# Later placement of the next batch's front work in a selective-scan layer, with its own pair of three-part buffers

## The chip, the cores and the metric

The kernel runs on one core of a Trainium2 chip. The metric is the device time of one execution in microseconds (us). TensorE is PE in the rows, VectorE is DVE, ScalarE is ACT, GpSimd is POOL, SyncE's queue of transfers is SPq.

## The reference, cut to what matters

Six layers run one after the other on x of shape (8, 512, 128): routed feed-forward, attention, routed feed-forward, routed attention with 16 experts, selective scan, routed attention again. The change touches the fifth alone:

```python
x, res = split(inputs @ W_in)                     # 256 channels each
x = silu(conv4(x) + b_conv)                       # depthwise, 4 taps
delta, B, C = split(inputs @ W_x, [64, 80])       # 64, 16 and 16 wide
delta = softplus(delta @ W_dt + b_dt)
h = exp(delta * A) * h + (delta * x * B)          # along 512 positions, 256 channels, 16 states
y = sum_over_states(h * C) + x * D
out = (y * silu(res)) @ W_out + b_out
```

## The kernel before, in words

The scan layer goes over 8 batches. A batch has 32 units: 16 states times 2 halves of 128 channels, each unit being a tile of 128 channels by 512 positions. Every engine has its own instruction list, written out over one clock `SCAN_CLOCK`. One tick of it is called a slot here; batch b owns slots 32b to 32b+31, and "slot 5" below means the sixth slot of a batch's period. Slots are only places in a list: an engine waits at a semaphore, never for a slot. The clock of an engine's list and the time at which it gets there can therefore differ from one engine to the next.

The main work of unit k is as follows. GpSimd makes `dB` (du times B, line 603) three slots ahead. ScalarE makes the decay, exp(dt*A), into one of two PSUM banks (line 861). It may start that for unit k+2 only when the scan of unit k has ended. VectorE scans (line 1574) and, one slot later, multiplies the state by C (line 1566); for the states in `ON_POOL` (2, 5, 8, 11, 14) GpSimd does that product (line 612). TensorE spreads row C of a state over 128 partitions into one of two PSUM banks (`spread_C`, line 1206; in odd slots, one slot ahead of the state's first unit, and only after VectorE's products two such states back) and adds the product into the batch's sum by a matmul with the identity (`sum_of`, line 1218), three slots after the unit, or six for a product of GpSimd. The sums of units 0 to 3 all stand in slot 7, because the bank is first emptied by the batch before (`back`, line 1554, slots 4 and 5) and then started by `skip_u` (line 1213, slots 5 and 6).

In between lies the `front` of the next batch, a generator on each engine that is advanced at fixed slots (`on_clock`). Its offsets count from the start of the period before its own batch, so a front begins at negative offsets, which are the last slots of the period before that. Its chain is: norm (VectorE), rstd (GpSimd), nmr (VectorE), xn (ScalarE), transposes xT (TensorE), xpad (ScalarE), first half of conv0 and dlt (TensorE), three copies of dlt (ScalarE: the first 16-bit part of B and C into `bcT3`, delta, and B and C for the transfer to memory), second half of conv0, two residual parts (TensorE and ScalarE), conv1, z0 and z1 with their softplus (ScalarE loads another function table for it), and res0 and res1 with their tanh. Steps of a front come last in their slot, after the sums and after `spread_C`.

The three-part tile `bcT3` is what `spread_C` reads. Before, it is one of three tiles shared with the routed layers; the copy for batch b waits for the last spread of batch b-3.

The lists of SyncE hold the transfer of B and C to memory (`bc_to_dram`) and the broadcasts back (`widen_B`, `widen_C`), in the same clock.

Of the kernel before, what the change touches and what calls it, by code (L numbers as in the profile page):

```python
# [25 lines left out]
NB = 8  # L26
# [98 lines left out]
ON_POOL = (2, 5, 8, 11, 14)  # L125
HRING = 8
DRING = 6
FRONT7 = {"xT": -11, "dlt": -8, "conv0": -7, "conv1": 2, "z0": 9, "z1": 12, "res0": 15, "res1": 17}
OUT7 = 7
FRONT_IN = {"xT": 7, "dlt": 7, "conv0": 2, "conv1": 2, "z0": 2, "z1": 7, "res0": 2, "res1": 7, "out": 7}  # L130
SCAN_CLOCK = range(-UNITS - 16, ALL + 12)


def on_pool(k):
# [75 lines left out]
def macaron(nc, x, wl, phase, WqT, bq, WkT, bk, Wv, bv, WoT, bo, gateT, expT, W_in, K_conv, b_conv, W_x,  # L210
            W_dt, b_dt, A_log, D, W_out, b_out, sim, gates, wqkv, wo2, out):
    with ExitStack() as ctx:
        def sb(name, shape, dt=F32):
            return ctx.enter_context(nc.sbuf_tensor(name, shape, dt))
# [106 lines left out]
        dt_ = [sb(f"dt{i}", [P, NH, L]) for i in range(2)]  # L321
        du = [sb(f"du{i}", [P, NH, L]) for i in range(2)]
        less = sb("less", [64, 32], BF16)
        Bs = prob + prT
        dB = [both[:, i, :] for i in range(DRING)]
        hc = [both[:, DRING + i, :] for i in range(HRING)]
# [6 lines left out]
        bc_dram = nc.dram_tensor("bc_dram", [NB, 2 * NS, L], F32).ap()  # L333
        bc_rows = xnT[0][0:2 * NS, :]
        hs = [sb(f"hs{i}", [P, L]) for i in range(HRING - RING)] + xe
        bcT3 = wT3
        Cs = [at2[:], qk_sb[:].rearrange("p j c -> p (j c)")]
        xn_odd = prob[0][:].rearrange("p (j c) -> p j c", j=NT)
        bias_rest, bias_part, bias_own = (t[0:3, 0:P + DI] for t in (az, ez, lz))
# [95 lines left out]
        def _(sp):  # L435
# [52 lines left out]

            def scan():
                for U in SCAN_CLOCK:  # L490
                    if (U + 4) % UNITS == 0 and 0 <= (U + 4) // UNITS + 1 < NB:
                        bc_to_dram((U + 4) // UNITS + 1)
                    if U % 2 and 0 <= (U + 9) // 2 < NB * NS:
                        widen_B((U + 9) // 2)
                    if U % 2 == 0 and 0 <= (U + 6) // 2 < NB * NS and (U + 6) // 2 % NS in ON_POOL:
                        widen_C((U + 6) // 2)
# [33 lines left out]
        def _(pool):  # L530
# [52 lines left out]
            def scan(layer):  # L583
                def front(b):
                    pool.wait_ge(xn_made, seen(NT * (layer * NB + b)))
                    rstd_of(layer * NB + b)
                    yield

                    for h in range(NH):
                        pool.wait_ge(dt_made, seen(NH * b + h + 1))  # L590
                        pool.wait_ge(u_made, seen(NH * b + h + 1))
                        pool.tensor_tensor(du[b % 2][:, h, :], dt_[b % 2][:, h, :], u2[b % 2][:, h, :], ALU.mult).then_inc(gates_made, 1)
                        yield

                def dB_of(k):

                    b, s, h = k // UNITS, k // NH, k % NH
                    if k % UNITS < NH:
                        pool.wait_ge(gates_made, seen(NH * b + h + 1))
                    pool.wait_ge(B_in[s % RING], 16 * (s // RING + 1))  # L600
                    if k >= DRING:
                        pool.wait_ge(h_made, seen(k + 1 - DRING))
                    pool.tensor_tensor(dB[k % DRING], du[b % 2][:, h, :], Bs[s % RING][:], ALU.mult).then_inc(dB_made, 1)  # L603

                def times_C(k):

                    n = states_on_pool(k // NH)
                    pool.wait_ge(C_in[n % 2], 16 * (n // 2 + 1))
                    pool.wait_ge(h_made, seen(k + 1))
                    if k >= HRING:  # L610
                        pool.wait_ge(hc_used, seen(SUM_RANK[k - HRING]))
                    pool.tensor_tensor(hc[k % HRING], hs[k % HRING][:], Cs[n % 2], ALU.mult).then_inc(hc_pool, 1)

                steps = on_clock(front, (-15, 15, 18))
                for U in SCAN_CLOCK:
                    if 0 <= U + 3 < ALL:
                        dB_of(U + 3)
                    for k in (U - 4, U - 3):
                        if 0 <= k < ALL and on_pool(k) and U == k + 3 + k % NH:
                            times_C(k)  # L620
                    due(steps, U)
# [36 lines left out]
        def _(act):  # L658
# [141 lines left out]
            def scan(layer):  # L800
                def front(b):
                    g, par = layer * NB + b, b % 2

                    act.wait_ge(nmr_made, seen(b + 1))
                    act.wait_ge(xT_ps, seen(g))
                    for j in range(NT):
                        act.activation(xn[:, j, :], tile(b, j), ACT.Identity, bias=nmr[:, j:j + 1], scale=rstd[:, j:j + 1]).then_inc(xn_made, 1)
                    yield
                    act.wait_ge(xT_ps, seen(g + 1))
                    act.activation(xpad[:, 1:L + 1], front_bank["xT"][:], ACT.Copy).then_inc(xT_sb, 1)  # L810
                    yield
                    def tanh_u(h):
                        act.wait_ge(bank7_ps, seen(IN7[f"conv{h}", b]))
                        act.wait_ge(u_made, seen(NH * b + h))
                        act.activation(th[:], front_bank[f"conv{h}"][:], ACT.Tanh, scale=0.5).then_inc(th_made, 1)

                    if b == 0:
                        act.preload_act_table_set("exp_and_others")
                    act.wait_ge(bank7_ps, seen(IN7["dlt", b]))
                    if b >= 3:  # L820
                        act.wait_ge(C_ps, seen(states_on_dve(NS * (b - 2))))
                    act.activation(bcT3[b % 3][0:32, :], front_bank["dlt"][DR:W3, :], ACT.Copy).then_inc(bcT_sb, 1)
                    act.activation(dlt[0:DR, :], front_bank["dlt"][0:DR, :], ACT.Copy).then_inc(dlt_sb, 1)
                    if b:
                        act.wait_ge(bc_out, 16 * b)
                    act.activation(bc_rows, front_bank["dlt"][DR:W3, :], ACT.Copy).then_inc(dlt_sb, 1)
                    yield
                    tanh_u(0)
                    yield
                    for part in (1, 2):  # L830
                        act.wait_ge(part_ps, seen(2 * b + part))
                        act.activation(bcT3[b % 3][32 * part:32 * (part + 1), :], front_bank["dlt"][0:32, :], ACT.Copy).then_inc(bcT_sb, 1)
                        yield
                    tanh_u(1)
                    yield
                    act.preload_act_table_set("natural_log_exp_and_others")
                    for h in range(NH):
                        n = 2 * (NH * b + h)
                        act.wait_ge(bank7_ps, seen(IN7[f"z{h}", b]))
                        act.activation(az[:], front_bank[f"z{h}"][:], ACT.Abs).then_inc(ez_made, 1)  # L840
                        act.wait_ge(ez_made, seen(n + 1))
                        act.activation(ez[:], az[:], ACT.Exp, scale=-1.0).then_inc(ez_made, 1)
                        yield
                        act.wait_ge(ez_made, seen(n + 2))
                        act.wait_ge(dt_made, seen(NH * b + h))
                        act.activation(lz[:], ez[:], ACT.Ln, bias=1.0).then_inc(ln_made, 1)
                        yield
                    act.preload_act_table_set("exp_and_others")
                    for h in range(NH):
                        act.wait_ge(bank7_ps, seen(IN7[f"res{h}", b]))  # L850
                        act.wait_ge(g_made, seen(NH * b + h))
                        act.activation(thr[:], front_bank[f"res{h}"][:], ACT.Tanh, scale=0.5).then_inc(thr_made, 1)
                        yield
# [6 lines left out]
                        act.wait_ge(h_made, seen(k + 1 - len(decay)))  # L860
                    act.activation(decay[k % len(decay)][:], dt_[b % 2][:, h, :], ACT.Exp, scale=A[:, h, s:s + 1]).then_inc(dA_made, 1)  # L861

                steps = on_clock(front, (-13, -10, -6, -5, -2, 1, 4, 11, 12, 13, 14, 16, 19))
                for U in SCAN_CLOCK:
                    if 0 <= U + 1 < ALL:
                        decay_of(U + 1)
# [9 lines left out]
        def _(pe):  # L876
# [250 lines left out]
            def scan(layer):  # L1127
# [15 lines left out]
                def front(b):  # L1143
# [28 lines left out]
                    for part in range(2):  # L1172
                        pe.wait_ge(dlt_sb, seen(2 * (b + 1)))
                        pe.wait_ge(bcT_sb, seen(3 * b + part + 1))
                        pe.matmul(front_bank["dlt"][0:32, :], ident[0:32, 0:32], bc_rows, start=True, stop=False)
                        m = pe.matmul(front_bank["dlt"][0:32, :], less[0:32 * (part + 1), :], bcT3[b % 3][0:32 * (part + 1), :], start=False, stop=True)
                        m.then_inc(part_ps, 1)
                        yield
                    yield from conv(1)
# [20 lines left out]
                def spread_C(s):  # L1200
# [2 lines left out]
                        pe.wait_ge(bcT_sb, seen(3 * (s // NS + 1)))  # L1203
                    if d >= 2:
                        pe.wait_ge(hc_dve, seen(NH * (d - 1)))
                    pe.matmul(C_bank[d % 2][:], pick[:, NS + s % NS, :], bcT3[s // NS % 3][:], start=True, stop=True).then_inc(C_ps, 1)

                def skip_u(b, h):

# [7 lines left out]
                    pe.wait_ge(hc_pool if pool else hc_dve, seen(products(k + 1, pool)))  # L1217
                    pe.matmul(bank[4 + k % NH][:], ident[:], hc[k % HRING], start=False, stop=(SUM_RANK[k] == sums_of(k // UNITS, k % NH))).then_inc(hc_used, 1)  # L1218

                steps = on_clock(front, (-11, -9, -8, -7, -4, -1, 0, 2, 9, 12, 15, 17), back, (OUT7,))  # L1220
                for U in SCAN_CLOCK:
                    for h in range(NH):
                        if 0 <= U < ALL and U % UNITS == 5 + h:
# [15 lines left out]
        def _(dve):  # L1239
# [280 lines left out]
            def scan(layer):  # L1520
# [52 lines left out]
                        dve.wait_ge(hc_pool if pool else hc_dve, seen(products(k - HRING + 1, pool)))  # L1573
                    dve.tensor_tensor_scan(hs[k % HRING][:], decay[k % len(decay)][:], dB[k % DRING], 0.0, ALU.mult, ALU.add).then_inc(h_made, 1)  # L1574

                steps = on_clock(front, (-16, -14, -3, 6, 13, 16, 18, 20), back, (4, 5, 10))
                for U in SCAN_CLOCK:
                    if 0 <= U < ALL:
                        scan_of(U)
# [41 lines left out]
```

## Time and profile before

| what | value |
| --- | --- |
| three runs | 1596.06, 1600.58, 1601.31 us, median 1600.58 |
| the profiled execution | 1601.31 us, span from first to last instruction 1599.5 us |
| busy over the span | PE 1390.7 (87%), DVE 1144.8 (72%), ACT 529.0 (33%), POOL 531.6 (33%) |
| scan layer | 727 to 1236 us of the span |
| a broadcast of B, `prob<-bc_dram` | 3.3 us from issue to landing, the median of 64 |

The profile is of that one execution. The shares over the span are means over six layers with different limits. The scan layer is read by itself below.

### The profile page before, as it was taken

Reading aid. Unit: us, or ns where it says so; the run is one execution under the profiler, and the core shown is the slowest. Engines: PE = TensorE matmul, PEld = TensorE weight load, DVE = VectorE, ACT = ScalarE, POOL = GpSimd, SP = SyncE. Lnnn points to the kernel's source line nnn. Section 1 sums busy time; section 2 is a strip of 40 time slices with the busy share of each in tenths; the row PEclk is TensorE's granted clock in tenths of the full one; section 3 lists DMA queues with packets and bytes.
Section 4 is the critical chain, followed back from the end, with each engine's and each line's share of the span. In section 5 each row is a group of like instructions: output and inputs, shape, how many; then the busy total and the mean of one; then the engine's idle time right before and its main releaser. Section 6 shows DMA issues by size and latency. Waiting matters only on the chain.

```text
span 1599.5 us, 21272 instructions
## 1 busy us (share of the span) xinstructions
PE 1390.7 (87%) x7178; PEld 1019.3 (64%) x7178; DVE 1144.8 (72%) x2582; ACT 529.0 (33%) x1015; POOL 531.6 (33%) x446
## 2 busy tenths in 40 slices
PE   2896886599999999986988988898987689999997
PEld 2793454588899999972333333343332689999996
DVE  3786674477677777532799999999998657777753
ACT  2203443210222222214556556556542022222221
POOL 1150000000000000001798999998996000000000
PEclk9998999699999999987899999999988799999999
DMA  4560000455333333300333332332331333333330
GB/s 146 208 211 0 1 1 1 145 192 194 107 107 107 107 107 107 107 1 22 101 94 87 99 99 89 99 105 86 96 105 40 107 107 113 113 113 114 114 114 14
DMA packets 93162, 155.11 MB, mean 97 GB/s; under 512 B 11703, under 2 KB 21374, under 8 KB 92926
## 3 DMA queue, kind: packets, MB, share of 16 engines
q1 hardware_dynamic: 93054, 153.76, 30.0%
q8 instruction: 57, 0.93, 0.2%
q14 instruction: 51, 0.42, 0.1%
HBM read 150.31 MB, written 3.41 MB: 96 GB/s over the span
## 4 chain that ended last, share of the span: by engine, by line
PE 63%; DVE 15%; issue 10%; POOL 6%; ACT 3%; DMA 2%; SPq 0%; DVEq 0%; POOLq 0%; ACTq 0%
PE bank L1103 21%; PE bank L1106 7%; PE bank L1218 6%; PE bank L960 4%; POOL both L603 3%; PE bank L991 3%; PE bank L1063 2%; DVE hs L1574 2%; PE bank L1048 2%; PE bank L1115 2%; PE bank L1157 2%; PE bank L1045 2%; DVE xe L1574 2%; DVE xe L1397 2%; PE bank L1000 2%
## 5 line engine op out<-in xcount | busy, mean ns | idle before, releaser
L1103 PE MATMUL bank<-wqkv_sb,xe 128*128 128x192 f32 x2048 | 368.4, 332 | 8.2 <-DVE xe L1517 8.2
L1103 PEld LDWEIGHTS bank<-wqkv_sb,xe 128*128 128x128 f32 x2048 | 337.5, 193 | 20.0 <-DVE xe L1517 11.3
L1218 PE MATMUL bank<-both,ident 128*128 128x512 f32 x512 | 262.3, 640 | 44.6 <-DVE both L1566 44.6
L571 POOL TENSOR_TENSOR rstd<-ve,half_neg 128x4 f32<-128x4 f32 x32 | 37.9, 1184 | 728.1 <-DVE ve L1272 728.1
L861 ACT ACTIVATE bank<-dt,A 128x512 f32<-128x512 f32 x256 | 176.1, 688 | 167.5 <-DVE hs L1574 88.9
L1218 PEld LDWEIGHTS bank<-both,ident 128*128 128x128 f32 x512 | 101.8, 206 | 172.1 <-issue 104.0
L603 POOL TENSOR_TENSOR both<-du,prT 128x512 f32<-128x512 f32 x128 | 160.9, 1272 | 7.3 <-DMA prT<-bc_dram 6.8
L1574 DVE TENSOR_TENSOR_SCAN xe<-bank,both 128x512 f32<-128x512 f32 x128 | 153.7, 1209 | 11.4 <-ACT bank L861 11.4
L603 POOL TENSOR_TENSOR both<-du,prob 128x512 f32<-128x512 f32 x128 | 160.3, 1273 | 1.9 <-DVE hs L1574 1.2
L960 PE MATMUL bank<-exp_sb,xe 128*128 128x128 f32 x1024 | 130.7, 284 | 28.8 <-DVE xe L1397 28.2
L1574 DVE TENSOR_TENSOR_SCAN hs<-bank,both 128x512 f32<-128x512 f32 x128 | 153.1, 1207 | 1.2 <-ACT bank L861 1.2
L960 PEld LDWEIGHTS bank<-exp_sb,xe 128*128 128x128 f32 x1024 | 122.3, 197 | 35.5 <-DVE xe L1397 35.2
L1106 PEld LDWEIGHTS bank<-wo_sb,xe 128*128 128x128 f32 x1024 | 131.1, 193 | 4.4
L1106 PE MATMUL bank<-wo_sb,xe 128*128 128x128 f32 x1024 | 131.1, 276 | 0.0
L1517 DVE TENSOR_TENSOR xe<-at,bank 128x512 f32<-128x512 f32 x128 | 87.7, 687 | 59.1 <-PE bank L1115 59.0
L1487 DVE TENSOR_REDUCE smax<-bank 128x1 f32<-128x128 f32 (+1 forms) x64 | 31.4, 491 | 100.7 <-PE bank L1048 81.1
L1517 DVE TENSOR_TENSOR xe<-xnT,dt 128x512 f32<-128x512 f32 x128 | 85.3, 688 | 15.2 <-DMA dt<-w_rows 9.4
L780 ACT ACTIVATE prT<-bank 128x128 f32<-128x128 f32 (+1 forms) x64 | 28.0, 437 | 193.1 <-PE bank L1055 193.1
L1517 DVE TENSOR_TENSOR xe<-xnT,du 128x512 f32<-128x512 f32 x128 | 84.3, 687 | 7.6 <-PE bank L1103 6.6
L991 PE MATMUL bank<-both 128*128 128x512 f32 x128 | 63.5, 632 | 5.1 <-ACT both L730 4.7
L1157 PE MATMUL bank<-xpad,wcv 128*128 128x512 f32 x128 | 66.9, 649 | 0.0
L1566 DVE TENSOR_TENSOR both<-hs,bank 128x512 f32<-128x512 f32 x96 | 63.0, 657 | 2.2 <-issue 1.5
(256 smaller groups left out, 1978.6 us busy)
## 6 DMA issues: line engine op xcount, KB each, us to landing
dt<-w_rows SPq DMA_DIRECT2D x128, 256.0 KB, 4.1
du<-w_rows SPq DMA_DIRECT2D x128, 256.0 KB, 4.7
prob<-bc_dram SPq DMA_DIRECT2D x64, 256.0 KB, 3.3
prT<-bc_dram SPq DMA_DIRECT2D x64, 256.0 KB, 3.3
dt<-g_dram SPq DMA_DIRECT2D x32, 256.0 KB, 6.1
du<-g_dram SPq DMA_DIRECT2D x32, 256.0 KB, 6.4
g<-g_dram SPq DMA_DIRECT2D x32, 256.0 KB, 6.8
u<-g_dram SPq DMA_DIRECT2D x32, 256.0 KB, 6.7
```

The costliest lines, as they stand in the source:

```text
L571: pool.tensor_tensor(rstd[:], ve[:], half_neg[:, 0:NT], ALU.pow).then_inc(ln_rstd, 1)
L603: pool.tensor_tensor(dB[k % DRING], du[b % 2][:, h, :], Bs[s % RING][:], ALU.mult).then_inc(dB_made, 1)
L861: act.activation(decay[k % len(decay)][:], dt_[b % 2][:, h, :], ACT.Exp, scale=A[:, h, s:s + 1]).then_inc(dA_made, 1)
L960: m = pe.matmul(bank[7 - b % 2][:, j * P:(j + 1) * P], xe[u % RING][:, j * P:(j + 1) * P], exp_sb[:, e, :], start=(e == 0 and j == 0), sto ...
L991: m = pe.matmul(bank[2 + k % 2][:], feat[:, 2 + c, k * P:(k + 1) * P], feat[:, c, :], start=(c == 0), stop=(c == 1))
L1103: m = pe.matmul(bank[4 + j // 2][:, (j % 2) * 3 * HD:(j % 2 + 1) * 3 * HD], x_e, wqkv_sb[:, e, :], start=(e == 0 and j % 2 == 0), stop=(e ...
L1106: m = pe.matmul(bank[7][:, j * P:(j + 1) * P], x_e, wo2_sb[:, e - E2, :], start=(e == E2 and j == 0), stop=(e == UNIT - 1 and j == NT - 1))
L1157: m = pe.matmul(to, wcv[:, tap, h * P:(h + 1) * P], xpad[:, tap:tap + L], start=False, stop=(tap == 3))
L1218: pe.matmul(bank[4 + k % NH][:], ident[:], hc[k % HRING], start=False, stop=(SUM_RANK[k] == sums_of(k // UNITS, k % NH))).then_inc(hc_used, 1)
L1517: dve.tensor_tensor(xe[i % RING][:], xnT[b % 2][:] if e < E2 else at2[:], w, ALU.mult).then_inc(xe_made, 1)
L1566: dve.tensor_tensor(hc[k % HRING], hs[k % HRING][:], C_bank[d % 2][:], ALU.mult).then_inc(hc_dve, 1)
L1574: dve.tensor_tensor_scan(hs[k % HRING][:], decay[k % len(decay)][:], dB[k % DRING], 0.0, ALU.mult, ALU.add).then_inc(h_made, 1)
```

## The change

The steps of the front move later by up to four slots, as the lists below show (z1 on TensorE stays in slot 12); the order within each front stays. The three-part tile gets two buffers of its own, and the wait of its first copy names the last spread of batch b-2. The clock starts two slots later. SyncE's transfer of B and C stands three slots later. One transposition follows between fronts: in GpSimd's slot -12 the front's rstd now stands behind the earlier front's second du.

```diff
-FRONT7 = {"xT": -11, "dlt": -8, "conv0": -7, "conv1": 2, "z0": 9, "z1": 12, "res0": 15, "res1": 17}
+FRONT7 = {"xT": -7, "dlt": -4, "conv0": -3, "conv1": 5, "z0": 11, "z1": 12, "res0": 17, "res1": 20}
-SCAN_CLOCK = range(-UNITS - 16, ALL + 12)
+SCAN_CLOCK = range(-UNITS - 14, ALL + 12)
+        bcT3 = [sb(f"bcT3{i}", [W3, L], BF16) for i in range(2)]
-        bcT3 = wT3
 # SyncE
-                    if (U + 4) % UNITS == 0 and 0 <= (U + 4) // UNITS + 1 < NB:
-                        bc_to_dram((U + 4) // UNITS + 1)
+                    if (U + 1) % UNITS == 0 and 0 <= (U + 1) // UNITS + 1 < NB:
+                        bc_to_dram((U + 1) // UNITS + 1)
 # GpSimd: rstd, du0, du1
-                steps = on_clock(front, (-15, 15, 18))
+                steps = on_clock(front, (-12, 17, 20))
 # ScalarE, ahead of the three copies
-                    if b >= 3:
-                        act.wait_ge(C_ps, seen(states_on_dve(NS * (b - 2))))
-                    act.activation(bcT3[b % 3][0:32, :], front_bank["dlt"][DR:W3, :], ACT.Copy).then_inc(bcT_sb, 1)
+                    if b >= 2:
+                        act.wait_ge(C_ps, seen(states_on_dve(NS * (b - 1))))
+                    act.activation(bcT3[par][0:32, :], front_bank["dlt"][DR:W3, :], ACT.Copy).then_inc(bcT_sb, 1)
 # ScalarE: xn, xpad, dlt copies, tanh0, part, part, tanh1, z0, ln0, z1, ln1, thr0, thr1
-                steps = on_clock(front, (-13, -10, -6, -5, -2, 1, 4, 11, 12, 13, 14, 16, 19))
+                steps = on_clock(front, (-10, -6, -3, -1, 1, 3, 7, 12, 13, 15, 16, 18, 22))
 # TensorE: xT, conv0a, dlt, conv0b, part, part, conv1a, conv1b, z0, z1, res0, res1
-                steps = on_clock(front, (-11, -9, -8, -7, -4, -1, 0, 2, 9, 12, 15, 17), back, (OUT7,))
+                steps = on_clock(front, (-7, -5, -4, -3, -1, 2, 3, 5, 11, 12, 17, 20), back, (OUT7,))
 # VectorE: norm, nmr, u0, u1, dt0, dt1, g0, g1
-                steps = on_clock(front, (-16, -14, -3, 6, 13, 16, 18, 20), back, (4, 5, 10))
+                steps = on_clock(front, (-13, -11, 1, 9, 15, 18, 20, 24), back, (4, 5, 10))
```

## Rows read from the trace of the kernel before

**Rows 1.** Busy time by stretch: us, PE, PEld, DVE, ACT, POOL, PEclk, DMA, GB/s
```profile
960.00:1018.00 58.00, 51.63 (x135) 21.47 (x134) 56.72 (x76) 34.64 (x54) 54.63 (x45) 0.97 0.29 96
```

**Rows 2.** Waits from 780 to 1300 us: total us, times, longest us
```profile
POOL rstd L571 <- DVE ve L1272: 80.4, 9, 27.8
...
ACT wT L822 <- PE bank L1168: 12.2, 6, 2.9
DVE xe L1574 <- ACT bank L861: 11.4, 19, 1.5
```

**Rows 3.** Timeline of DVE: start us, us, engine line operation [idle before <-releaser]
```profile
984.25 1.21 DVE L1574 TENSOR_TENSOR_SCAN xe<-bank,both 128x512 f32<-128x512 f32 x1
...
995.58 1.22 DVE L1574 TENSOR_TENSOR_SCAN xe<-bank,both 128x512 f32<-128x512 f32 x1 [0.47 <-ACT bank L861]
...
1011.00 1.21 DVE L1574 TENSOR_TENSOR_SCAN xe<-bank,both 128x512 f32<-128x512 f32 x1
...
1017.85 1.21 DVE L1574 TENSOR_TENSOR_SCAN hs<-bank,both 128x512 f32<-128x512 f32 x1
1018.98 0.65 DVE L1566 TENSOR_TENSOR both<-hs,bank 128x512 f32<-128x512 f32 x1
1019.56 1.21 DVE L1574 TENSOR_TENSOR_SCAN hs<-bank,both 128x512 f32<-128x512 f32 x1
```

**Rows 4.** Timeline of PE where a front begins
```profile
982.07 2.07 PE L1218 MATMUL bank<-both,ident 128*128 128x512 f32 x2 [4.93 <-DVE both L1566]
984.38 1.12 PE L1148 MATMUL bank<-ident,xn 128*128 128x128 f32 x4 [0.24 <-DVE g L1545]
...
989.10 0.38 PE L1155 MATMUL bank<-ones,bias 3*128 3x512 bf16 x1
...
991.23 1.02 PE L1218 MATMUL bank<-both,ident 128*128 128x512 f32 x2
992.09 1.02 PE L1168 MATMUL bank<-xpad,wx_sb 128*96 128x512 f32 x2
```

**Rows 5.** Timeline of ACT around the copies of dlt
```profile
991.15 0.69 ACT L861 ACTIVATE bank<-dt,A 128x512 f32<-128x512 f32 x1 [0.42 <-DVE hs L1574]
993.15 0.59 ACT L822 ACTIVATE wT<-bank 32x512 bf16<-32x512 f32 x1 [1.31 <-PE bank L1168]
...
994.88 0.67 ACT L861 ACTIVATE bank<-dt,A 128x512 f32<-128x512 f32 x1
```

**Rows 6.** Timeline of PE behind the emptied banks, slots 5 to 9
```profile
1011.22 1.10 PE L1213 MATMUL bank<-u,Dmat 128*128 128x512 f32 x2 [0.31 <-DVE both L1554]
1012.16 0.38 PE L1206 MATMUL bank<-wT,pick 96*128 96x512 bf16 x1
1012.93 1.10 PE L1213 MATMUL bank<-u,Dmat 128*128 128x512 f32 x2 [0.40 <-DVE both L1554]
...
1017.30 0.38 PE L1206 MATMUL bank<-wT,pick 96*128 96x512 bf16 x1
...
1019.82 1.02 PE L1218 MATMUL bank<-both,ident 128*128 128x512 f32 x2
```

**Rows 7.** Timeline of ACT and of DVE at the first z step
```profile
1020.80 0.69 ACT L861 ACTIVATE bank<-dt,A 128x512 f32<-128x512 f32 x1 [1.02 <-DVE hs L1574]
1021.51 1.28 ACT L836 ACT_TABLE_LOAD   x1
...
1023.97 0.67 ACT L861 ACTIVATE bank<-dt,A 128x512 f32<-128x512 f32 x1
...
1024.67 1.22 DVE L1574 TENSOR_TENSOR_SCAN xe<-bank,both 128x512 f32<-128x512 f32 x1 [0.48 <-ACT bank L861]
```

**Rows 8.** Timelines of ACT and DVE at the first scan of the layer
```profile
766.51 0.60 ACT L815 ACTIVATE th<-bank 128x512 f32<-128x512 f32 x1
...
768.32 1.28 ACT L861 ACTIVATE bank<-dt,A 128x512 f32<-128x512 f32 x2
...
769.02 2.34 DVE L1574 TENSOR_TENSOR_SCAN hs<-bank,both 128x512 f32<-128x512 f32 x2 [1.20 <-ACT bank L861]
```

More of the change, by code:

```diff
@@ L831, in front @@
                         act.wait_ge(part_ps, seen(2 * b + part))
-                        act.activation(bcT3[b % 3][32 * part:32 * (part + 1), :], front_bank["dlt"][0:32, :], ACT.Copy).then_inc(bcT_sb, 1)
+                        act.activation(bcT3[par][32 * part:32 * (part + 1), :], front_bank["dlt"][0:32, :], ACT.Copy).then_inc(bcT_sb, 1)
                         yield
@@ L1175, in front @@
                         pe.matmul(front_bank["dlt"][0:32, :], ident[0:32, 0:32], bc_rows, start=True, stop=False)
-                        m = pe.matmul(front_bank["dlt"][0:32, :], less[0:32 * (part + 1), :], bcT3[b % 3][0:32 * (part + 1), :], start=False, stop=True)
+                        m = pe.matmul(front_bank["dlt"][0:32, :], less[0:32 * (part + 1), :], bcT3[par][0:32 * (part + 1), :], start=False, stop=True)
                         m.then_inc(part_ps, 1)
@@ L1205, in spread_C @@
                         pe.wait_ge(hc_dve, seen(NH * (d - 1)))
-                    pe.matmul(C_bank[d % 2][:], pick[:, NS + s % NS, :], bcT3[s // NS % 3][:], start=True, stop=True).then_inc(C_ps, 1)
+                    pe.matmul(C_bank[d % 2][:], pick[:, NS + s % NS, :], bcT3[s // NS % 2][:], start=True, stop=True).then_inc(C_ps, 1)
                 def skip_u(b, h):
```

## The prediction, made before the changed kernel ran

> **What bounds the kernel now.** I read the scan layer alone, first by stretches, then by waits, then line by line on each engine over one period. Over 58 us VectorE is busy for 56.72, TensorE for 51.63, GpSimd for 54.63, ScalarE for 34.64 [rows 1]. The waits say who gives way: GpSimd has a regular wait for VectorE's norm, ScalarE waits for TensorE's dlt six times, 12.2 us together, and VectorE waits in 19 places for a decay of ScalarE, 11.4 us together [rows 2]. So VectorE sets the time, and all that the change can do in the steady state is to shrink or to stretch its idle time. It adds and removes no operation of VectorE. Of the 11.4 us, about 0.68 a period in six periods is at the z steps (0.48 in [rows 7], then 0.2 at z1), 1.1 is the first period's z step, and the rest, 6.2 us or 1.04 in each of six periods, is at the copies of dlt, the mildest of which is 0.47 [rows 3].
>
> The unit of account is VectorE's slot. A scan advances it 1.13 us and a product 0.58 (1017.85, 1018.98, 1019.56 in [rows 3]). A slot is 1.71, or 1.13 where GpSimd has the previous unit's product (slots 5, 6, 11, 12, 17, 18, 23, 24, 29, 30), and each front or back operation of VectorE adds about 0.6. TensorE advances 0.86 for a sum (two matmuls, 991.23 to 992.09 in [rows 4]), the same for a pair of matmuls of a front.
>
> **The startup: a gain.** Ahead of the first scan ScalarE works through the second front. Before, tanh and one part copy stand before the first two decays: 766.51 to 768.32, and VectorE sits idle until the scan at 769.02 [rows 8]. After, tanh stands in slot -1, behind the first decay, and the part copy in slot 1. That gives 1.8 us. SyncE's transfer moving behind two broadcasts helps GpSimd here too, but GpSimd isn't what VectorE waited for [rows 8]; I add nothing. The clock's two slots fewer are empty slots and cost nothing.
>
> **The copies of dlt: a loss.** Set T at the end of the earlier front's last operation on VectorE, g1; it releases bank 7 for the transposes. Before, T is 984.25 [rows 3], and TensorE has the transposes at T+0.1 [rows 4]. They cover slot 21 (-11). Behind them four sums, then conv0a at T+4.85 and, after one more sum, dlt from T+7.84 to T+8.86 [rows 4]. ScalarE goes on at 993.15 and has the next decay ready 2.43 later: three copies and one decay, 993.15 to 994.88 and 0.7 [rows 5]; VectorE scans at 995.58 [rows 3].
> After, T is the end of slot 24. Sums ahead of dlt are three (units 24; 25 and 22) instead of five. xpad is done at about T+2.5, as before, since ScalarE's place behind g1 is the same. So conv0a T+2.7 to 4.8 (2.13 as 989.10 to 991.23), two sums to 6.55, dlt to T+7.6 at its end. That is 1.3 earlier than before. But the copies stand in slot 29, and the scan whose decay is held behind them is that of slot 31. From T VectorE has four slots of 1.71 and the two short ones, 29 and 30: it wants that decay at T+9.1. Without any new wait it would be ready at 7.6+2.45 = 10.05, a stall of 0.95.
> With it: the copy now waits for the last spread of batch b-2 (state 15), which TensorE has in slot 29, one slot behind dlt, after the sums of units 26 and 23. That is 1.72 and the spread's 0.38 after dlt's issue ends at 7.4, so T+9.5. The decay is ready at T+12.0, and the stall is 2.9. Behind this wait on ScalarE are the delta copy, SyncE's transfer and every decay; VectorE waits for these. Fronts 2 to 7 meet it: 6 x 2.9 = 17.4 us. GpSimd runs on meanwhile, and the B broadcast behind the delayed transfer, state 4's, is wanted only in slot 5: I cost it at nothing (without that cover it would be the 3.3 us of a landing, in the table above).
> Part of this may run at the lower clock, 1.2 GHz: after an idle of 4.93 a sum takes 2.07 instead of 1.02 [rows 4]. TensorE has gaps of some 2 us in slots 19 to 24 after the change, so I take 0.5 a period for the front behind them, between nothing and the 1.7 by which conv0a's four matmuls would lengthen: 3 us. Sum for the copies: 20.4, against 6.2 before.
>
> **conv1b behind skip_u: a loss.** Set Y at the start of slot 5's scan, 1011.00 [rows 3], when yg has freed the first bank. Before, conv1b (1.72) is over by then; TensorE has even waited 0.31 and 0.40 around slot 5 [rows 6]. After, conv1b is in slot 5, behind skip_u and the spread, and ahead of the second skip_u. It cannot fill the gap before skip_u, since the list is in order. So it shifts what follows: 1012.16 + 0.3 + 1.72 = 1014.2 for the second skip_u instead of 1012.93, or 1.25. The spread of state 4 moves from 1017.30 [rows 6] to 1018.55 and ends at 1018.95. VectorE wants it at 1018.40 (its u1 operation has left the stretch, hence 0.58 earlier than 1018.98 [rows 3]): a stall of 0.6. Six periods: 3.4 us. The first has no bank to wait for and is free of it.
>
> **The first z step: a loss.** ScalarE needs 3.85 from the decay ahead of it to the one behind: 1020.80 to 1024.67, of which 1.28 is the table load [rows 7]. Before, its slot 11 has in its reach the addition of slot 10 on VectorE, 0.6, and the stall is 0.48. In slot 12 the reach is two scans and one product without it, so the stall is 0.48 + 0.6, about 1.1. The matmul z0 also comes later: it was ahead of the four sums of slots 10 and 11, and is now behind them and a spread. From the sum at 1019.82 [rows 6] moved by 1.25 to 1021.07: five sums 4.3, spread 0.22, z0 1.02, end at 1026.6. ScalarE has its table at 1025.7 and waits; two operations (1.15) and a decay (0.7) later the decay is there at 1028.5. VectorE, after the 0.6 above, wants it at 1026.4. Stall 2.1. The second z step moves to slot 15, among products, and its 0.2 goes. So 6 x 2.1 + 1.15 for the first period = 13.7, against 6 x 0.68 + 1.1 = 5.2 before.
> The table load's price decides here. The load takes 1.28, begins 0.02 behind the decay and Abs follows at its end [rows 7]. The Trainium skill (ScalarE: Activation LUTs, What ACT_TABLE_LOAD costs) adds a drain of about 1.38 us to each switch. By that rule the stall of 0.48 before would have been 1.9; the trace shows none of it, and by the rule one would add up to 1.4 us a period to the new stall. The measurement decides.
>
> Other steps: tanh, part copies, xn with the last tanh (slot 22) and the load for tanh in slot 18 lie behind products or the norm's 1.8 us on VectorE; their work is under the room of two scans, and I cost them at nothing, at most the 0.2 that z1 shows. GpSimd's du ahead of rstd delays rstd only if du is late; its dt comes in slot 18, ahead of the norm in slot 19.
>
> **Sum.** -1.8 + (20.4 - 6.2) + 3.4 + (13.7 - 5.2) = +24.3. On the profiled execution's 1601.3 that is 1625.6; the median of the runs shown lies 0.7 lower, so I forecast 1624.9.
>
> **Rivals.**
> - *The new wait is hidden.* TensorE reaches the last spread before the copies would start. It needs two sums to be done earlier; for it speaks that TensorE's load before dlt falls by two sums. Then 0.95 + 0.5 instead of 3.4: 12 us less, 1613. Against: in slot 29 the spread is behind dlt in the same list, always.
> - *conv1b isn't late.* TensorE catches up in slots 5 to 11, the spread costs nothing and z0 is there at the table's end: 3.4 + 6 x 1.0 less, 1615.
> - *TensorE at half rate.* Every front from T at the lower clock: 6 x 1.2 more, and as much again if the four sums before z0 are touched: 1632 to 1639. For it: one sum here is at 2.07 already [rows 4]. The Trainium skill (TensorE: Matmul & The Clock Gate, Part 1) says idle TensorE falls to the throttled state, in line with this row; the new layout has more idle time.
> - *Faster.* The later dlt does what its sums suggest: the copies begin before T+6.65 (9.1 less 2.45), and no decay is late there. Then all 6.2 go, with startup 1.8; with z as it was, 1592.6. It turns at T+6.65; even dlt alone ends at 7.6, so the case needs TensorE a full microsecond ahead of my list and the spread with it. Against it: the 2.45 of three copies and a decay [rows 5] and the short slots 29 and 30.
> - *Nothing*, losses and gains within 4.8 us.
>
> **Chances.** Forecast with both losses 0.50; wait hidden 0.12; conv1b not late 0.12; half rate 0.12; faster 0.08; nothing 0.06. A measurement of this kernel tells 0.3%, or 4.8 us, from no change. Faster 0.08, same 0.06, slower 0.86. The range, 1607 to 1636, leaves out the faster case, no change, and the half rate's upper half; the forecast's own is 1617 to 1632.
>
> **What would show it.** In the changed trace: the first scan 1.8 us sooner after the second front's dlt copies; ScalarE's first dlt copy released by the spread, not by dlt, in fronts 2 to 7 (two sums between), and VectorE idle about 3 us at slot 31's scan; VectorE idle at the product of slot 9 for 0.6, released by the spread; 2.1 at slot 14's scan with ScalarE waiting for z0 behind its table load; GpSimd busy the same and idle longer; a period of 62 us instead of 58.5. I am wrong if VectorE's idle time there is as before, if TensorE runs ahead of its slots, or if the sums keep to another order than the clock's.

## The result and the profile after

The changed kernel takes 1628.95 us (median of 4, 1627.81 to 1631.58) against 1600.41 of the kernel before in the same series: a ratio of 1.0185, 95% interval 1.0169 to 1.0202, or 28.5 us slower. The forecast was 24.3 slower, 1624.9 in a range from 1607 to 1636. The profiled execution took 1626.3 us with a span of 1624.5, 25.0 more than that of before.

The scan layer by itself, from VectorE's first nmr to its last addition, goes from 508.6 (727.00 to 1235.59) to 535.6 us (724.91 to 1260.49), 27.0 more. The other layers, which the change doesn't touch, took 2.0 less in this execution, so the layer's own time is the sharper gauge below. It is not free of chance either. From nmr to the first scan, kernels with the same startup lists took 40.2 to 41.8 us. In the last batch VectorE's first yg (its read of the finished sum, line 1554) waited 1.5 in some profiles and 2.9 to 3.3 in others. Differences of up to 3 us between two profiles can be that.

The waits of the changed kernel from 780 to 1300 us answer to [rows 2]: total, times, longest.

```profile
DVE xe L1574 <- ACT bank L861: 37.4, 13, 5.5
...
ACT bcT L822 <- PE bank L1206: 22.7, 6, 5.2
```

VectorE waits 37.4 us for decays instead of 11.4. ScalarE's first copy of dlt is released six times by line 1206, the spread, and no longer by line 1168, dlt. The layer starts as forecast, and each of the six later periods has the same three idle places. Timeline of VectorE, waiting instructions only (the first scan, slot 9 of the first period, one set of the three places, and the longest wait of all):

```profile
765.10 2.43 DVE L1574 TENSOR_TENSOR_SCAN hs<-bank,both 128x512 f32<-128x512 f32 x2 [9.58 <-ACT bank L861]
782.02 0.69 DVE L1566 TENSOR_TENSOR both<-hs,bank 128x512 f32<-128x512 f32 x1 [1.39 <-issue]
...
1016.33 1.22 DVE L1574 TENSOR_TENSOR_SCAN xe<-bank,both 128x512 f32<-128x512 f32 x1 [3.06 <-ACT bank L861]
...
1035.67 0.69 DVE L1566 TENSOR_TENSOR both<-hs,bank 128x512 f32<-128x512 f32 x1 [0.40 <-DVE hs L1574]
...
1045.16 1.22 DVE L1574 TENSOR_TENSOR_SCAN xe<-bank,both 128x512 f32<-128x512 f32 x1 [1.95 <-ACT bank L861]
...
1144.43 1.22 DVE L1574 TENSOR_TENSOR_SCAN xe<-bank,both 128x512 f32<-128x512 f32 x1 [5.50 <-ACT bank L861]
```

In the order of slots these are slot 31 (3.06, 4.66, 5.28, 3.06, 3.06, 5.50 in the six periods, 24.6 together), slot 9 (0.40, six times) and slot 14 (1.95, six times, and 1.10 in the first period). At slot 9 the row names the last scan, but that one had ended 0.40 earlier; what ended 0.09 ahead of the product is the spread of state 4 on TensorE:

```profile
1035.20 0.38 PE L1206 MATMUL bank<-bcT,pick 96*128 96x512 bf16 x1
```

From one slot 9 to the next a period is 62.8 us twice, and 64.4, 65.0 and 65.3 where slot 31 waited longest. The forecast named 62; its own terms for a period (2.4, 0.6 and 1.4 more than before) make 62.9 of the 58.5. On TensorE, where the front begins, the same stretch as [rows 4], and on ScalarE as [rows 5]:

```profile
1010.85 1.02 PE L1168 MATMUL bank<-xpad,wx_sb 128*96 128x512 f32 x2
1011.71 1.88 PE L1218 MATMUL bank<-both,ident 128*128 128x512 f32 x4
1013.43 0.38 PE L1206 MATMUL bank<-bcT,pick 96*128 96x512 bf16 x1
```

```profile
1013.90 0.59 ACT L822 ACTIVATE bcT<-bank 32x512 bf16<-32x512 f32 x1 [2.73 <-PE bank L1206]
...
1015.63 1.28 ACT L861 ACTIVATE bank<-dt,A 128x512 f32<-128x512 f32 x2
```

Two sums stand between dlt and the last spread, the spread ends at 1013.81, and the copy starts 0.09 later. g1 ends at 1004.10 here, so dlt is issued until T+7.6, the spread ends at T+9.7 and the scan starts at T+12.2; the forecast had 7.4, 9.5 and 12.0. The z step on ScalarE answers to [rows 7]:

```profile
1041.14 1.28 ACT L836 ACT_TABLE_LOAD   x1
1043.29 0.60 ACT L840 ACTIVATE az<-bank 128x512 f32<-128x512 f32 x1 [0.86 <-PE bank L1182]
```

### The profile page after: what moved, and what is told of

It is laid out like the page before. It is cut to its first block, busy times and chain, and to the rows that moved or that the text cites. A ratio compares the mean times of both kernels' runs of the same rounds, so it can differ in the third digit from the quotient of the medians.

```text
span 1624.5 us, 21273 instructions
## 1 busy us (share of the span) xinstructions
PE 1394.4 (86%) x7178; PEld 1012.0 (62%) x7178; DVE 1147.2 (71%) x2582; ACT 528.8 (33%) x1015; POOL 534.1 (33%) x446
## 4 chain that ended last, share of the span: by engine, by line
PE 65%; DVE 16%; issue 9%; ACT 4%; POOL 3%; DMA 2%; SPq 0%; DVEq 0%; POOLq 0%; ACTq 0%
PE bank L1103 21%; PE bank L1106 7%; PE bank L1218 7%; PE bank L960 4%; DVE hs L1574 3%; PE bank L1157 3%; PE bank L991 3%; PE bank L1063 2%; DVE both L1566 2%; PE bank L1048 2%; DVE xe L1574 2%; PE bank L1115 2%; PE bank L1045 2%; PE bank L1000 2%; DVE xe L1397 2%
## 5 line engine op out<-in xcount | busy, mean ns | idle before, releaser
L571 POOL TENSOR_TENSOR rstd<-ve,half_neg 128x4 f32<-128x4 f32 x32 | 37.9, 1184 | 706.7 <-DVE ve L1272 706.7
L1218 PEld LDWEIGHTS bank<-both,ident 128*128 128x128 f32 x512 | 94.5, 197 | 179.4 <-DVE both L1566 86.4
L1574 DVE TENSOR_TENSOR_SCAN xe<-bank,both 128x512 f32<-128x512 f32 x128 | 152.5, 1208 | 37.7 <-ACT bank L861 37.4
L1157 PE MATMUL bank<-xpad,wcv 128*128 128x512 f32 x128 | 70.3, 677 | 0.0
```

The costliest lines, as they stand in the source:

```text
L571: pool.tensor_tensor(rstd[:], ve[:], half_neg[:, 0:NT], ALU.pow).then_inc(ln_rstd, 1)
L1157: m = pe.matmul(to, wcv[:, tap, h * P:(h + 1) * P], xpad[:, tap:tap + L], start=False, stop=(tap == 3))
```

## The experiments

The scan layer's time in each profile is set against 535.6 of the changed kernel and 508.6 of the kernel before.

**Three buffers instead of two.** The wait alone is undone.

```diff
-bcT3 = [... for i in range(2)]
+bcT3 = [... for i in range(3)]
-if b >= 2: act.wait_ge(C_ps, seen(states_on_dve(NS * (b - 1))))
+if b >= 3: act.wait_ge(C_ps, seen(states_on_dve(NS * (b - 2))))
```

The tile's index becomes `b % 3` wherever it is used.

> The changed kernel with three buffers of its own for the three-part tile, so that the first dlt copy waits for the last spread of batch b-3, as before the change; all places in the lists stay. My account: in the changed kernel the copy is released by the spread of slot 29, which ends 1.94 us behind dlt in six fronts. Without that wait the gate is dlt itself, VectorE's idle time at slot 31's scan falls from 3.06 to about 1.1 (from 4.1 to 2.2 in the mean), and the time by 6 x 1.94 = 11.6, from 1629 to 1617. Rival (the places alone do it: three copies are too long for the two short slots whatever gates them, and the wait is covered): idle stays above 2.5, the time within 4 us of the changed kernel's.

Measured: 1619.5 us, ratio 1.0132 (1.0116 to 1.0148); the layer 527.7. VectorE at the first slot 31 of the layer:

```profile
822.57 1.22 DVE L1574 TENSOR_TENSOR_SCAN xe<-bank,both 128x512 f32<-128x512 f32 x1 [1.06 <-ACT bank L861]
```

Three of the six are at 1.06, exactly 2.0 below 3.06; the others are 4.32, 2.67 and 2.66, together 12.8 instead of 24.6. The wait costs 11.8 us of idle time, as expected, of which the layer shows 7.9 and the median 9.4. In this profile the first scan came 1.6 later after nmr, and the last batch waited 2.4 longer, which makes up the difference. The 1.06 that is left at full clock belongs to three copies in front of two short slots: the forecast's own figure without the wait was 0.95.

**conv1b ahead of skip_u.** TensorE's list `(..., 2, 3, 5, 11, ...)` becomes `(..., 2, 3, 4, 11, ...)`.

> The changed kernel with TensorE's second half of conv1 in slot 4 instead of 5, that is ahead of the first skip_u and in the 1.45 us that TensorE is idle there. My account: what follows skip_u comes 1.2 us sooner; the 0.40 at slot 9's product and ScalarE's 0.86 for z0 behind its table load go, 6 x 1.26 = 7.6, 1629 to 1621. z0's stall stays at 1.1, the table load's part. Rival (TensorE is late in slots 7 to 11 because of four sums at once, not of conv1b): the product's 0.40 or ScalarE's wait for z0 stays, gain under 4 us.

Measured: 1625.9 us, ratio 1.0173 (1.0157 to 1.019); the layer 531.2. Slot 9's 0.40 is gone in six periods, slot 14's 1.95 is 1.37, and ScalarE waits 0.28 for z0 instead of 0.86. So 5.9 us of idle time went in six periods, not 7.6: 0.58 of z0's lateness of 0.86 came from conv1b. The 0.28 that stays is probably the five sums ahead of it, which no run takes away. The first period's wait at slot 9 was 1.39 and is 1.27 here, so conv1b is not its reason. The median shows 3.0, and its interval overlaps the changed kernel's: by the time alone the rival (under 4 us) can't be excluded, by the rows most of the account holds. In this profile the last batch's two yg operations wait 5.4 us for sums at the lower clock, against 2.5 in the changed kernel's.

**Copies two slots later.** ScalarE's list `(-10, -6, -3, -1, ...)` becomes `(-10, -6, -1, 0, ...)`; buffers and wait stay.

> The changed kernel with ScalarE's three copies of dlt in slot -1 instead of -3 and its first tanh in slot 0; TensorE's list and the wait stay. My account: the loss is not the wait by itself but which decay is queued behind it. From slot 31 the next decay held up is that of the second scan of the next batch, wanted 3.4 us later, and the gate (the spread) is open by then: VectorE's idle time there falls from 24.6 in all to between 0 and 4, the time from 1629 to about 1607. Rival (the copies are late for what follows: the parts, the transfer of B and C, the first tanh): the loss moves to slots 0 to 3 and the time stays within 8 us of the changed kernel's.

Measured: 1615.9 us, ratio 1.0115 (1.0098 to 1.0132); the layer 522.5, 13.1 less and not 22. All waits at slot 31's scan are gone, with the wait for the spread still there. What came in their place, on VectorE and on TensorE:

```profile
1007.03 0.69 DVE L1566 TENSOR_TENSOR both<-xe,bank 128x512 f32<-128x512 f32 x1 [1.11 <-issue]
...
1025.89 0.69 DVE L1566 TENSOR_TENSOR both<-hs,bank 128x512 f32<-128x512 f32 x1 [0.90 <-DVE hs L1574]
```

```profile
1006.56 0.38 PE L1206 MATMUL bank<-bcT,pick 96*128 96x512 bf16 x1
```

The product of unit 30 now waits for the spread of state 15 itself, which ends at 1006.94, 0.09 ahead of it, and slot 9's product waits 0.90 instead of 0.40. With VectorE no longer idle, TensorE's own lateness shows: 1.1 and 0.9 a period. Neither theory was whole: the queued decay was most of the loss, and a second wait, for the same spread, lay right under it.

**z one slot later.** ScalarE's list `(..., 7, 12, 13, 15, ...)` becomes `(..., 7, 13, 14, 15, ...)`.

> The changed kernel with ScalarE's first z step in slot 13 instead of 12 and its Ln in slot 14. My account: from slot 13 the room is two scans and three products (4.0 us) instead of one product (2.8), and ScalarE needs 3.85; z0 is there too. The stall of 1.95 in six periods and 1.10 in the first goes: 12.8 us, 1629 to 1616. Rival (z0's lateness on TensorE sets it): 6 x 0.86 stays somewhere, gain 7 us or less; or VectorE's dt0 in slot 15 takes the wait over from the scan, gain near nothing.

Measured: 1619.8 us, ratio 1.0134 (1.0118 to 1.015); the layer 530.2. The stall is 0.51 in every period, not nothing, so 9.2 us of idle time went. My count was off: from slot U the reach holds the products of slots U-1, U and U+1, and slot 12 has none. It is two products (3.4), not three (4.0), against the 3.9 that ScalarE needs. The same count gives 1.1 for slot 12, which is what the changed kernel shows in its first period, and 0.5 for slot 13. In this profile the waits at slot 31 are 6.29, 6.36, 4.66 and three times 3.06, 26.5 together instead of 24.6: two fronts were later than any of the changed kernel's, which ate 1.9.

**The kernel before, copies one slot later.** ScalarE's list `(-13, -10, -6, -5, ...)` becomes `(-13, -10, -5, -4, ...)`.

> The kernel before the change with ScalarE's copies of dlt in slot -5 instead of -6 and its first tanh in -4 instead of -5; nothing else. My account: one slot later, the decay queued behind the copies is wanted behind three products and two scans instead of two, and VectorE's six waits at the copies, 6.2 us together, go down to under 1; time lower by 5 to 6, ratio 0.9965. Rival (the copies' waits are TensorE's lateness with dlt, which stays, or what they delay is wanted as soon: parts, tanh): the waits move and the ratio stays within 0.998 to 1.002.

Measured: 1598.2 us, ratio 0.9995 (0.9982 to 1.0008); no difference that can be told. The six waits at the scans went, and six others came, 3.7 us together, on the product of unit 30. The first and longest:

```profile
825.91 0.69 DVE L1566 TENSOR_TENSOR both<-xe,bank 128x512 f32<-128x512 f32 x1 [1.25 <-issue]
```

At one of the others (1001.14) the spread of state 15 had started at 1000.67 and lasted 0.38. There TensorE is late by 0.41 where ScalarE was by 0.47. The layer gained 3.2 us (505.4), which the runs don't resolve. The rival was right in the time and in that the waits move; but it named dlt, and what VectorE waits for now is the spread.

**All places mended.** The lists, with the two buffers and their wait kept:

```diff
-FRONT7: "dlt": -4, "conv0": -3
+FRONT7: "dlt": -3, "conv0": -2
-ScalarE (-10, -6, -3, -1, 1, 3, 7, 12, 13, 15, 16, 18, 22)
+ScalarE (-10, -6, -1, 0, 1, 3, 7, 14, 15, 16, 17, 18, 22)
-TensorE (-7, -5, -4, -3, -1, 2, 3, 5, 11, 12, 17, 20)
+TensorE (-7, -5, -3, -2, -1, 2, 3, 4, 11, 12, 17, 20)
-VectorE (-13, -11, 1, 9, 15, 18, 20, 24)
+VectorE (-13, -11, 1, 9, 16, 18, 20, 24)
-GpSimd (-12, 17, 20)
+GpSimd (-12, 18, 20)
```

> The changed kernel with all places mended: TensorE's dlt in slot -3 and second half of conv0 in -2 (so that the last spread is ahead of dlt), its second half of conv1 in slot 4; ScalarE's copies in slot -1, tanh in 0, z steps in 14 to 17; VectorE's first dt in 16 and GpSimd's du in 18. The two buffers and their wait stay. My account: the three losses were places, not work, so of VectorE's added idle time only what TensorE's lower clock costs is left: 0.3 to 1 a period. Against the run with the copies alone moved (1616): z 12, slot 9's product 4, the spread's 1.1 a period 5; 1595, ratio to the kernel before 0.997, the startup's 1.8 and the z steps' 5 of before gained. Rival (the two buffers' wait or TensorE's load as such costs what is left): ratio above 1.003.

Measured: 1597.6 us, ratio 0.9989 (0.9977 to 1.0002); the layer 501.1, that is 34.5 below the changed kernel and 7.5 below the kernel before. At slots 14 and 31 one wait of 0.26 is left, with one of 0.83 for a decay just behind it; 0.65 stays at slot 9 in five periods, 0.96 in one. By its time it can't be told from the kernel before (0.997 was expected), and 2.6 of the layer's 7.5 lie in the last batch, where the waits differ from profile to profile. The loss was all in the places: with TensorE's last spread ahead of dlt, and the other steps in these slots, the two buffers and their wait cost nothing that the run shows.

**Six more matmuls where TensorE has gaps.** The changed kernel with, at the end of slots 21 to 26, a matmul of 512 columns into conv0's idle bank:

```diff
+if U % UNITS in (21, 22, 23, 24, 25, 26) and 1 <= U // UNITS + 1 < NB:
+    (wait as conv0 does)
+    pe.matmul(front_bank["conv0"][:], ident[:], wcv[:, 0:2, :]..., start=True, stop=True)
```

> The changed kernel with one more matmul of 512 columns (0.86 us) at the end of each of slots 21 to 26 on TensorE, into the idle bank of conv0, which conv0 overwrites: pure added work in the stretch where TensorE has gaps. My account: three of six fronts begin at the lower clock because of these gaps, which is the difference between the stalls of 3.06 and those of 4.66 to 5.50; with TensorE busy there all six are near 3.06, 6 us less in all; ratio to the kernel before 1.014 against the changed kernel's 1.0185. Rival (more work on TensorE only delays xT, dlt and the spread, or the clock falls elsewhere): stalls at or above 4.1 in the mean, time the same or up to 5 us more.

Measured: 1648.6 us, ratio 1.0308 (1.0287 to 1.0328); the layer 555.8. The stalls at slot 31 are 6.14 to 6.54, 37.9 us together. The added matmul of slot 21 must wait for the bank, which g0 releases:

```profile
1006.56 2.07 PE L1234 MATMUL bank<-wcv,ident 128*128 128x512 f32 x2 [3.28 <-DVE g L1549]
```

So it made a gap of 3.28 of its own, ran at the lower clock, and held the sums behind it. Of the rival the delay was right, and the loss was larger than either account had: 19.6 us more than the changed kernel, where it allowed 5. The run says nothing on the clock's share.

**The same in the mended kernel.** The two edits together.

> The kernel with the mended places and the added matmuls in slots 21 to 26, both. My account: what the clock leaves in the mended kernel (up to 1 us a period) goes too: 3 us below it, ratio 0.995. Rival: with VectorE no longer idle, TensorE has no room, and six matmuls a period make it late at slot 9 or the last spread: slower than the mended kernel without them.

Measured: 1612.2 us, ratio 1.0076 (1.0058 to 1.0093); the layer 521.9. In each of six periods VectorE waits 1.7 to 2.1 for the last spread, 0.83 for a decay behind it, and 0.96 at slot 9. Slower than without, as the rival said.

**Two matmuls only,** at the ends of slots 24 and 26.

> The changed kernel with two added matmuls of 512 columns only, at the ends of slots 24 and 26 on TensorE, where it was idle for 1.48 and 1.05 us, so that they delay little. My account: this tells the clock's part from the delay that six of them gave: if TensorE's gaps at the start of a front are what lets the clock fall, fewer of the six stalls at slot 31 are above 3.1, and the mean falls from 4.1 toward 3.1, up to 6 us. Rival (the clock falls for the gaps ahead of slot 24): the number of slow fronts stays at about three, the time within 3 us of the changed kernel's.

Measured: 1626.0 us, ratio 1.0173 (1.0153 to 1.0193); the layer 534.5. Four of the six stalls at slot 31 are 3.06, the others 3.77 and 3.75, 19.8 together instead of 24.6. In all six fronts the four matmuls of conv0 ran at the full clock, also in the two with the longer stalls, where the clock had been low until the added matmul of slot 24:

```profile
1006.85 1.98 PE L1158 MATMUL bank<-xpad,wcv 128*128 128x512 f32 x4
```

More work on TensorE made VectorE wait 4.9 us less. One profile has only six fronts, so the number of slow ones proves little: it is three, three, two and three in the changed kernel and the runs with three buffers, conv1b earlier and z later. But in those four profiles each slow front added at least 1.6 to its stall, and here 0.7. The median is 2.9 lower and its interval overlaps the changed kernel's. In this execution the first scan came 1.6 later after nmr, and the last batch waited 1.0 longer at a product and 1.5 for its sums.

**u1 ahead of slot 9's wait.** The mended kernel, VectorE's list with 8 in place of 9.

> The kernel with the mended places and VectorE's second u operation in slot 8 instead of 9. My account: the one idle time left in each period, 0.65 at slot 9's product, is a wait for the spread of state 4, which TensorE has behind four sums; the u operation (0.58) put ahead of it fills the wait: 6 x 0.58 = 3.5 us less in the scan layer than in the mended kernel, ratio to the kernel before 0.997. Rival (the operation then waits for its tanh): the idle time stays, only its place changes.

Measured: 1591.8 us (1588.5 to 1594.4), ratio 0.9955 (0.9937 to 0.9973), so 0.45% faster than the kernel before; the layer 500.2. The waits of 0.65 are gone from slot 9. In their place 0.45 stands at the product of unit 12, in slot 13, so 1.5 of idle time went in six periods and not 3.5. The layer is only 1.0 below the mended kernel's, with a startup that took 1.4 longer in this profile. That doesn't explain the whole step in the ratio, from 0.9989 to 0.9955; the rest stays open.

## Why the prediction came out as it did

- *What bounds the layer.* Right. VectorE's work is unchanged, and its idle time accounts for the loss: 41.5 us in the layer's stalls after (24.6 + 12.8 + 2.4 + 1.4 + 0.3) against 12.1 before is +29.4, the startup -1.8, the last batch -3.1 (a product waited 1.54 before and not after, the first yg 3.03 and then 1.48). VectorE's busy time in the layer grew by 2.0 (453.7 to 455.7). That leaves 0.5 of the 27.0.
- *How close, and how much of it luck.* For these stalls the forecast had 14.2, 3.4 and 8.5, together +26.1, and they came to +29.4, so it was 3.3 short. In the profiled pair the last batch gave 3.1 back, for which the forecast had no term. Three runs with the changed kernel's last batch (three buffers, copies later, two matmuls) had the first yg at 2.9 to 3.0 again, so this is a matter of the execution: the profiled 27.0 and 25.0 lie near 24.3 partly by luck.
- *Startup.* Right. The first scan starts 2.42 behind the second front's first dlt copy (762.68 to 765.10) and started 4.36 behind it before (764.66 to 769.02), 1.94 less; five other profiles with the same startup lists have 2.42 or 2.43 too. From nmr to the first scan 42.02 became 40.19 (769.02 less 727.00, 765.10 less 724.91): 1.83 against 1.8 forecast, but this stretch was 40.3 to 41.8 in those five, so that agreement is partly luck.
- *Copies of dlt.* The mechanism was right, and the wait was tested by itself. The term was undersized: 24.6 instead of 20.4. At the full clock it is 3.06 against 2.9. The other three fronts were at 4.66 to 5.50, so the clock's share is 1.04 a period where I took 0.5 out of a bound of 1.7. In the three the sum behind the transposes, the bias matmul and conv0 took 1.61, 2.22 and 2.46 longer than in the front at 1005.94, and the stalls were longer by 1.60, 2.22 and 2.44. One of them:

```profile
939.19 1.12 PE L1148 MATMUL bank<-ident,xn 128*128 128x128 f32 x4 [1.49 <-DVE g L1545]
940.90 2.07 PE L1218 MATMUL bank<-both,ident 128*128 128x512 f32 x2 [0.59 <-DVE both L1566]
...
943.44 3.03 PE L1157 MATMUL bank<-xpad,wcv 128*128 128x512 f32 x4
```

  The sum takes 2.07 instead of 1.12 and conv0's four matmuls 3.03 instead of 1.98. With the two matmuls that fill gaps ahead of conv0, conv0 took 1.98 in all six fronts, and the waits were 19.8 instead of 24.6. The half-rate rival held in half of the fronts, where I gave it to all or none.
- *conv1b behind skip_u.* Right in place and release, 0.40 instead of 0.6. Wrong for the first period, which I called free of it: 1.39 at slot 9. There TensorE waits 1.68 for a part copy that the change moved (0.45 before), and that copy was costed at nothing. The first half of conv1 runs at the lower clock right after, but it did so in the kernel before too; how the 1.39 divides between them was not tested. After, and last the row of before:

```profile
767.81 1.60 PE L1175 MATMUL bank<-xnT,ident 32*32 32x512 f32 x2 [1.68 <-ACT bcT L832]
...
770.41 3.78 PE L1157 MATMUL bank<-xpad,wcv 128*128 128x512 f32 x4
```

```profile
770.14 3.59 PE L1157 MATMUL bank<-xpad,wcv 128*128 128x512 f32 x4
```

- *z.* 1.95 instead of 2.1, and z0 late by 0.86 behind its table load, of which conv1b is 0.58. 12.8 in all against 13.7. The slot's count, with 3.9 for load, two operations and decay, gives both the 1.10 and the 0.51. The Trainium skill (ScalarE: Activation LUTs, What ACT_TABLE_LOAD costs) adds a drain of about 1.38 us to each switch; the trace doesn't agree, as there is no room in the count for 1.38 more.
- *Rivals.* "Wait hidden", "conv1b isn't late" and "faster" did not occur. "Faster" had its condition at T+6.65, and the gate was at T+9.7.

What stays open: the profiled difference is 25.0 and the medians' 28.5, because the profiled execution of before lies 0.9 above its median and that of the changed kernel 2.7 below. Whether the number of fronts at the lower clock or the last batch makes executions differ so is not shown. Nor is it shown what decides in which periods the clock falls.

## What to carry to other kernels

A stall on an engine that works through its list in order is priced by what is queued behind it: here by the one decay behind the three copies, and by whether the next slots of the engine that sets the time are long or short. For each moved step, count that engine's work between the instruction that releases the queued one and the instruction that wants it, and compare it with the step's own time; that count, with its 3.9 taken from the 0.48 of the kernel before, gives 1.1, 0.5 and 0.95 where 1.10, 0.51 and 1.06 were measured. The 0.5 was counted right only after the run, so count each slot's products by name. Before a buffer ring is shortened, place the releasing instruction ahead of the waiting one in every list, and expect a second engine close behind the first when the wait is gone.

## What of the hardware was not expected

In the same list and behind the same gap of 1.5 us, the four transposes at the start of a front took 1.12 in two periods (939.19 above) and 0.66 in others:

```profile
1004.23 0.66 PE L1148 MATMUL bank<-ident,xn 128*128 128x128 f32 x4 [1.48 <-DVE g L1545]
```

The gap behind them is then 0.59 or 1.05, shorter where the transposes were slow. So gaps of this size were followed by the lower clock in some periods and not in others. Two added matmuls there (0.86 us each) made VectorE's total wait at slot 31 shorter, and six made it longer: 24.6 without, 19.8 and 37.9 us.
